# Separate schedules for start, full turns and end, and the attention scores of one layer in two row halves of the array

### What does this kernel compute?

```python
def _gat_heads(x, adj, W, a):                      # 4 heads of 256, then once more with 1 head
    Wh = jnp.einsum('bnf,hfo->bhno', x, W)
    f1 = jnp.einsum('bhno,ho->bhn', Wh, a[:, :O])
    f2 = jnp.einsum('bhno,ho->bhn', Wh, a[:, O:])
    e = f1[:, :, :, None] + f2[:, :, None, :]
    e = jnp.where(e > 0, e, LEAKY_ALPHA * e)
    e = jnp.where(adj[None, None] > 0, e, NEG_INF)
    attn = jax.nn.softmax(e, axis=-1)
    return jnp.einsum('bhnm,bhmo->bhno', attn, Wh)

def layer0(x):
    h = jax.nn.elu(_gat_heads(x, adj, W_heads, a_heads))
    h = jnp.transpose(h, (0, 2, 1, 3)).reshape(B, N, -1)
    out = jax.nn.elu(_gat_heads(h, adj, W_out[None], a_out[None])[:, 0])
    y = jnp.maximum(out @ w1 + b1, 0.0) @ w2 + b2 + out
    return layernorm(y) * ln_gamma + ln_beta

def layer1(h):                                     # 8 heads of 32
    q, k, v = [split_heads(h @ W.T + b) for W, b in ((Wq, bq), (Wk, bk), (Wv, bv))]
    scores = jnp.einsum('bhqd,bhkd->bhqk', q, k) / np.sqrt(32)
    attn = jax.nn.softmax(jnp.where(mask, -jnp.inf, scores), axis=-1)
    return merge_heads(jnp.einsum('bhqk,bhkd->bhqd', attn, v)) @ Wo.T + bo

x = layernorm(x + layer0(x))
x = layernorm(x + layer1(x))
```

### Which lines change?

All engines get written-out orders for the first turns (groups 0 to 6), new orders in the loop, and written-out orders for the end. In the loop a piece may run one turn earlier or later than the rest of its stage: `f_product` moves from stage X to A, the `gat` products from A to B, `gat2` from B to D, `x1_t`, `q` and `k` from D to C, `mha` and the probabilities' transpose of the second half from C to E. The loop makes 11 passes instead of 12. Each product's PSUM place is chosen anew. The preparation of the weights is cut into pieces and spread over the start, and the first weight transfer is in two halves. `add_scores` runs once for both pairs of heads: the first pair from rows 0 to 63, the second from rows 64 to 127, in turn, into two banks. For that `f_t` and `pick_r` hold the same sum in both halves, and `f_low` works on all 128 rows.

```diff
-    ("add_scores_0", "b6", "A", "leaky_0"), ("add_scores_1", "b5", "A", "leaky_1"),
-    ("proj", "b7", "E", "y2_ready"), ("qk_scores_0", "d0", "C", "qk_exp_0"), ("qk_scores_1", "d1", "C", "qk_exp_1"),
...
+    ("f_t", "b5", "A", "f_t_low"), ("gat_1", "d0", "B", "gat_ready_1"), ("gat2", "b7", "D", "gat2_ready"),
+    ("x1_t", "b4", "C", "x1_t_low"), ("add_scores_0", "b6", "A", "leaky_0"),
+    ("add_scores_1", "b5", "A", "leaky_1"), ("qk_probs_t_1", "d1", "E", "qk_pt_ready_1"),
+    ("gat_0", "d0", "B", "gat_ready_0"), ("q", "d1", "C", "q_ready"), ("k", "b5", "C", "k_ready"),
+    ("ffn1", "b7", "D", "hid_high"), ("qk_scores_0", "d0", "C", "qk_exp_0"),
+    ("qk_scores_1", "d1", "C", "qk_exp_1"), ("mha_t", "b6", "E", "mha_t_low"), ("h_t", "b5", "D", "h_t_ready"),
+    ("wh2_1", "b4", "B", "wh2_ready_1"), ("wh2_0", "b5", "B", "wh2_ready_0"), ("proj", "b7", "E", "y2_ready"),
+    ("ffn2", "b6", "D", "y_ready"), ("f2_t", "d0", "B", "f2_t_ready"), ("wh_0", "d1", "A", "wh_ready_0"),
+    ("add2_scores", "b5", "B", "add2_sum_f"), ("wh_1", "d0", "A", "wh_ready_1"),
+    ("p_t_0", "b5", "A", "p_t_ready_0"), ("v", "b6", "C", "v_ready"), ("p_t_1", "b4", "A", "p_t_ready_1"),
+    ("qk_probs_t_0", "d1", "C", "qk_pt_ready_0"), ("p2_t", "b7", "B", "p2_t_ready"),
 ]
...
-    FULL = LAGS["E"] + 3
-    TURNS = (NG - FULL) // 2
-    LOOPED = NG
-    assert FULL + 2 * TURNS == NG and x.shape[1:] == (P, F)
+    FULL = LAGS["O"] + 2
+    LAST = NG - 2
+    TURNS = (LAST - FULL) // 2
...
+        def loop(eng, body):
+
+            with eng.Fori(0, TURNS) as turn:
+                for u in range(2):
+                    it = Count(FULL + u, 2, turn)
+                    body({s: it.plus(-lag) for s, lag in LAGS.items()}, it)
...
-            def add_scores(hp, g, it):
-                pe.wait_ge(*read(f"add_scores_{hp}", it, g))
-                ps = at(f"add_scores_{hp}", g)
-                by_graph = ps[:, 0:512].rearrange("p (h b m) -> p b h m", h=2, b=G)
+            def add_scores(g, it):
+                for hp in range(2):
+                    pe.wait_ge(*read(f"add_scores_{hp}", it, g))
+                halves = [(hp, at(f"add_scores_{hp}", g), slice(hp * HALF, (hp + 1) * HALF)) for hp in range(2)]
                 for b in range(G):
-                    pe.matmul(by_graph[:, b], f_t[:, b, :], pick_r[:, 2 * hp:2 * hp + 2, :],
-                              start=(b == 0), stop=False, skip_group_check=True)
+                    for hp, ps, rows in halves:
+                        by_graph = ps[:, 0:512].rearrange("p (h b m) -> p b h m", h=2, b=G)
+                        pe.matmul(by_graph[:, b], f_t[rows, b, :], pick_r[rows, 2 * hp:2 * hp + 2, :],
+                                  start=(b == 0), stop=False, skip_group_check=True)
                 for h in range(2):
-                    mm = pe.matmul(ps[:, h * G * P:(h + 1) * G * P], pick_r[:, HA + 2 * hp + h, :],
-                                   f_t[:].rearrange("p b n -> p (b n)"), start=False, stop=True,
-                                   skip_group_check=True)
-                mm.then_inc(pe_done[f"add_scores_done_{hp}"], 1)
+                    for hp, ps, rows in halves:
+                        mm = pe.matmul(ps[:, h * G * P:(h + 1) * G * P], pick_r[rows, HA + 2 * hp + h, :],
+                                       f_t[rows].rearrange("p b n -> p (b n)"), start=False, stop=True,
+                                       skip_group_check=True)
+                mm.then_inc(pe_done["add_scores_done"], 1)
 
...
-            def body(g, live, it):
-                X, A, B, D, C, E = [stage in live for stage in "XABDCE"]
-                if it.first(1):
-                    keep_busy(3)
-                    pe.wait_ge(prepared["idents_ready"], 2)
-                    pe.wait_ge(prepared["mask_ready"], 1)
-                if it.first(3):
-                    pe.wait_ge(prepared["small_low"], len(small_w))
...
+            pe.wait_ge(prepared["wf_steps"], 6)
+            f_product(group[0], None)
+            out_scores(0)
+            pe.wait_ge(dve_done["f_t_low"], 1)
+            keep_busy(3)
+            add_scores(group[0], None)
+            pe.wait_ge(prepared["wh_low"], 2)
+            wh_product(1, group[0], None)
+            wh_product(0, group[0], None)
+            out_scores(1)
+            pe.wait_ge(dve_done["add_norm"], 1)
+            probs_transposed(0, group[0], None)
+            probs_transposed(1, group[0], None)
+            f_product(group[1], None)
+            gat_product(0, group[0], None)
+            gat_product(1, group[0], None)
+            pe.wait_ge(act_done["f_t_high"], 2)
+            pe.wait_ge(dve_done["f_t_low"], 2)
+            add_scores(group[1], None)
+            wh_product(0, group[1], None)
+            wh_product(1, group[1], None)
...
+            def body(g, it):
+                f_product(g["A"], it)
+                gat_product(1, g["B"], it)
+                gat2_product(g["D"], it)
+                x1_transposed(g["C"], it)
+                add_scores(g["A"], it)
+                qk_probs_transposed(1, g["E"], it)
+                gat_product(0, g["B"], it)
+                qk_product("q", wq_w, g["C"], it)
+                qk_product("k", wk_w, g["C"], it)
+                ffn1(g["D"], it)
+                qk_scores(g["C"], it)
+                mha(g["E"], it)
+                h_transposed(g["D"], it)
+                wh2_product(1, g["B"], it)
+                wh2_product(0, g["B"], it)
+                proj(g["E"], it)
+                ffn2(g["D"], it)
+                f2_transposed(g["B"], it)
+                wh_product(0, g["A"], it)
+                add2_scores(g["B"], it)
+                wh_product(1, g["A"], it)
+                pe.wait_ge(dve_done["add_norm"], g["A"].plus(1).value())
+                probs_transposed(0, g["A"], it)
+                v_product(g["C"], it)
+                probs_transposed(1, g["A"], it)
+                qk_probs_transposed(0, g["C"], it)
+                add2_probs_transposed(g["B"], it)
+
+            loop(pe, body)
+            last = [Count(NG - 1 - back) for back in range(8)]
+            for _, place, stage, last_read in PRODUCTS:
+                held[place] = (by_name[last_read], LAST - LAGS[stage])
+            f_product(last[2], None)
...
-                for c in (0, LOW):
+                for c in (0, LOW, HALF, HALF + LOW):
                     dve.tensor_copy(stage_f[:, :, c:c + 2 * HA].rearrange("p k (t h) -> p k h t", h=HA), scores)\
-                        .then_inc(prepared["head_scores_copied"], 1)
-                dve.wait_ge(prepared["head_scores_copied"], 2)
-                dve.tensor_copy(wf_w[:, :, 0:HALF], stage_f[:, :, 0:HALF]).then_inc(prepared["wf_high"], 1)
-                dve.wait_ge(prepared["wf_high"], 1)
-                dve.tensor_tensor(wf_w[:, :, HALF:P], stage_f[:, :, 0:HALF], wf_w[:, :, 0:HALF].bitcast(F32), ALU.subtract)\
-                    .then_inc(prepared["wf_parts"], 1)
+                        .then_inc(prepared["wf_steps"], 1)
+                dve.wait_ge(prepared["wf_steps"], 4)
+                dve.tensor_copy(wf_w[:], stage_f[:]).then_inc(prepared["wf_steps"], 1)
+                dve.wait_ge(prepared["wf_steps"], 5)
+                scores, high = [t[:].rearrange("p k (a r) -> p k a r", a=2) for t in (stage_f, wf_w)]
+                dve.tensor_tensor(high[:, :, :, 2 * HA:4 * HA], scores[:, :, :, 0:2 * HA], high[:, :, :, 0:2 * HA].bitcast(F32),
+                                  ALU.subtract).then_inc(prepared["wf_steps"], 1)
+
...
-                low = flat(f_t[LOW:LOW + 2 * HA], "b n")
-                dve.tensor_tensor(low, at("f_t", g)[LOW:LOW + 2 * HA, 0:G * P], low.bitcast(F32), ALU.subtract)\
-                    .then_inc(dve_done["f_t_low"], 1)
+                rows = flat(f_t[:], "b n")
+                dve.scalar_tensor_tensor(out=rows, in0=rows.bitcast(F32), scalar=low_rows[:, 0:1], in1=at("f_t", g)[:, 0:G * P],
+                                         op0=ALU.mult, op1=ALU.add).then_inc(dve_done["f_t_low"], 1)
...
+            def body(g, it):
+                y_scale(g["C"])
+                y1_rows(g["C"])
+                y1_moments(g["C"])
+                qk_sums(1, g["E"])
+                qk_normalise(1, g["E"])
+                x1_rows(g["C"])
+                f_low(g["A"])
+                gat(1, g["B"])
+                gat2(g["D"])
+                x1_low(g["C"])
+                leaky(1, g["A"])
+                gat2_low(g["D"])
+                gat_high_1(g["B"])
...
```

More of the change, by code:

```diff
@@ L264, in at @@
         def at(product, g):
-            place = g.turn is None and LAST_PLACES.get((product, g.base)) or PLACE[product]
+            place = g.turn is None and OTHER_PLACES.get((product, g.base)) or PLACE[product]
             return bank[place]
@@ L301, in upto @@
         def upto(name, g, part=1):
+            if g.turn is not None:
+                return g.plus(1).value()
```

(319 more changed lines are left out.)

1257 lines of the change are left out of this document (813 added, 444 removed), and 62 rows, old and new, of tables (LAST_PLACES, OTHER_PLACES, PRODUCTS).

### What did one profiled run look like?

How to read it: one execution, slowest core, us unless ns; L and a number is a source line. 1 busy time by engine, 2 the same in 40 slices (tenths; PEclk the granted TensorE clock), 3 DMA queues, 4 the chain that set the end, 5 groups by cost and what they waited for, 6 DMA issues and landing times.

```text
span 1105.2 us, 27666 instructions
## 1 busy us (share of the span) xinstructions
PE 1072.4 (97%) x9622; PEld 1003.5 (91%) x9622; DVE 972.0 (88%) x3404; ACT 879.2 (80%) x2736; POOL 361.0 (33%) x494
## 2 busy tenths in 40 slices
PE   8989999999999999999999999999999999999985
PEld 8878999999999999999999999999999999999975
DVE  4578888999998999998899999899999899998897
ACT  5558878878877888887887887887887788888676
POOL 1332333322333322333323233333233332233442
PEclk9999999999999999999999999999999999999999
DMA  8000000010000000000000000000000000000000
GB/s 279 20 20 21 21 30 2 29 30 30 29 28 13 16 28 28 28 28 27 1 28 28 28 28 28 0 28 28 28 28 28 7 21 28 28 19 20 1 21 30
DMA packets 27893, 32.37 MB, mean 29 GB/s; under 512 B 2710, under 2 KB 23450, under 8 KB 27594
## 3 DMA queue, kind: packets, MB, share of 16 engines
q1 hardware_dynamic: 27200, 31.47, 9.2%
q10 hardware_dynamic: 650, 0.34, 0.1%
HBM read 23.41 MB, written 8.39 MB: 29 GB/s over the span
## 4 chain that ended last, share of the span: by engine, by line
PE 91%; DVE 3%; ACT 3%; issue 1%; DMA 0%; POOL 0%; POOLq 0%; DVEq 0%; ACTq 0%
PE b L445 24%; PE d L436 16%; PE b L452 12%; PE d L615 11%; PE d L573 5%; PE b L436 4%; PE b L689 3%; PE d L484 3%; PE b L670 3%; PE b L563 2%; PE b L463 1%; PE b L466 1%; PE b L626 1%; PE b L533 1%; PE b L606 1%
## 5 line engine op out<-in xcount | busy, mean ns | idle before, releaser
L907 ACT ACTIVATE qk_p<-d,qk_max 128x128 f32<-128x128 f32 x480 | 171.3, 436 | 1.1 <-DVE qk_max L1368 1.1
L1222 POOL TENSOR_TENSOR h_res<-h_res,b_r 128x256 f32<-128x256 f32 x64 | 51.6, 826 | 309.9 <-ACT h_res L937 309.9
L907 ACT ACTIVATION_READ_ACCUMULATOR qk_p<-d,qk_max 128x1 f32 x480 | 132.8, 277 | 0.0
L615 PE MATMUL d<-add_pt,wh 128*128 128x128 f32 x1024 | 127.6, 278 | 0.5 <-issue 0.3
L615 PEld LDWEIGHTS d<-add_pt,wh 128*128 128x128 f32 x1024 | 119.1, 192 | 7.0 <-issue 6.3
L445 PE MATMUL b<-wo_w_high,gat_gp_high 128*128 128x258 f32 x504 | 123.8, 283 | 1.0 <-issue 1.0
L445 PE MATMUL b<-wo_w_low,gat_gp_high 128*128 128x258 f32 x504 | 123.8, 283 | 0.0
L1208 POOL TENSOR_TENSOR vare<-mv,eps 128x2 f32<-128x2 f32 x96 | 33.9, 353 | 273.8 <-DVE mv L1339 273.8
L1368 DVE CUSTOM_DVE_ANT_0 d<-d,mask 128x128 f32<-128x128 f32 x480 | 120.8, 326 | 0.3 <-issue 0.3
L1256 POOL TENSOR_TENSOR gat_gp_low<-gat_g,gat_gp_high 128x1024 fp32r<-128x1024 f32 x32 | 76.1, 2378 | 119.5 <-ACT gat_gp_high L997 119.5
L942 ACT ACTIVATE wh<-d 128x1024 f32<-128x1024 f32 x64 | 67.9, 1063 | 52.0 <-PE d L436 51.9
(11 more groups left out here) (249 smaller groups left out, 3532.2 us busy)
## 6 DMA issues: line engine op xcount, KB each, us to landing
x_in<-in_xT SPq DMA_DIRECT2D x32, 256.0 KB, 3.2
x_res<-in_x SPq DMA_DIRECT2D x32, 256.0 KB, 3.2
out_x<-out_s SPq DMA_DIRECT2D x31, 256.0 KB, 2.2
gat_g<-in_W_headsT SPq DMA_DIRECT2D x1, 1024.0 KB, 5.3
wh<-in_W_heads SPq DMA_DIRECT2D x2, 512.0 KB, 8.8
qk_p<-in_W_outT SPq DMA_DIRECT2D x1, 1024.0 KB, 10.4
shared<-in_W_out SPq DMA_DIRECT2D x1, 1024.0 KB, 12.7
qk_pt<-in_w SPq DMA_DIRECT2D x2, 256.0 KB, 9.0
```

Of the source, the lines that this page charges most:

```text
L615: mm = pe.matmul(ps[:, k * P:(k + 1) * P], wh[:, b, k * P:(k + 1) * P], add_pt[:, k // KC, b, :], start=True, stop=True)
L907: a = act.activation(qk_p[:, r, ob, b, :], at(f"qk_scores_{half}", g)[:, j * P:(j + 1) * P], ACT.Exp, bias=mx[:, j:j + 1], scale=-1.0, acc ...
```

### How fast was the old version?

| | before |
|---|---|
| time, median of 3 | 1107.18 us |
| the profiled execution's own time | 1107.02 us |
| its span | 1105.2 us |
| granted TensorE clock, mean | 0.999 |
| TensorE (PE) busy | 1072.4 us, 97% |
| weight load (PEld) busy | 1003.5 us, 91% |
| VectorE (DVE) busy | 972.0 us, 88% |
| ScalarE (ACT) busy | 879.2 us, 80% |
| GpSimd (POOL) busy | 361.0 us, 33% |
| TensorE's share of the chain that ended last | 91% |

### What did the forecast say?

The prediction took TensorE to bound the kernel: 1107 us, less 16 for the additive scores, 4 at the start and 2 at the end, plus 1 of new waits, gives 1086 us, between 1076 and 1097.

### Faster or slower?

Run time went up by 4.9%.

The changed kernel took 1160.86 us, the median of four runs (1155.54 to 1166.19), against 1107.26 us before: a ratio of 1.0487, 95% interval [1.0432, 1.0543]. It is 53.6 us slower, where 21 us less were forecast. The profiled execution took 1163.71 us, with a span of 1161.9 us.

What follows compares the result with a forecast made beforehand.

Steps and rivals of the forecast that it cites:

- TensorE bounds the kernel: From 240 to 1000 us TensorE, busy 755.96 of 760 us, sets the time; reordering alone wins at most 4 us.
- Two row halves side by side give 0.5 us a group, 16 us in all.: Additive scores on TensorE: paired matmuls fall from 1.12 to about 0.6 us a group, 16 us over 32 groups.
- Start 4 us won, end 2 us.: Smaller weight pieces win 4 of 11.5 idle us at the start; the new order wins 2 us at the end.
- 1 us of new waits in the loop: Loop: less VectorE slack and two score banks needed free together add 1 us to the kernel's time.
- the strongest rival: Loop cycle through VectorE and ScalarE outlasts TensorE's turn: 1 us wait in each of 32 groups, 1118 us; slower 0.04.

### Why was the prediction wrong?

**Main cause.** In the changed loop a chain closes over the turn, from one transpose of x1 on TensorE through ScalarE, VectorE and GpSimd to the next, and it is 34.2 us long, where a turn took 32.86 us before. One link of it is VectorE's scaling of the feed-forward rows, which ran at the same time as GpSimd's addition of a bias and took 1.81 us, where it takes 0.88 us by itself. With only that addition moved in GpSimd's order, and nothing changed on another engine, the kernel took 1119.85 instead of 1160.86 us: 41.0 of the 53.6 us lost. In the profiled executions the loop's 23 turns became 40.8 us shorter (806.0 to 765.2 us), in two parts. A turn at full clock fell from 34.25 to 33.27 us, which is the 0.93 us of the collision and makes 22.5 us. And TensorE's wait in the circle fell from 2.1 us in most turns to 1.3 us at most, and with that the granted clock stayed at 2.4 GHz in the loop, worth 18.2 us. In the changed kernel 12 of 23 turns had a stretch at 1.2 GHz, behind a wait of 2.1 us, and took 35.2 to 35.9 us; other turns with the same wait kept 2.4 GHz, and what decides between them stays open. The Trainium skill, "TensorE: Matmul & The Clock Gate", section "Part 1: The HAM clock gate (the "warmup" mystery)", says that the clock is gated by how busy the array has been. The trace agrees: with filler matmuls put into the wait the clock was 0.995 instead of 0.969 and no turn was of the long kind (1154.86 us).

**"TensorE bounds the kernel", so less work on it means a shorter turn: this failed, and the rest stood on it.** It was read from a busy time of 755.96 of 760 us in the middle of the kernel before. With 1.87 us of TensorE's work a turn left out of that kernel, its turn stayed at 32.86 us and its time at 1104.02 us; TensorE waited for VectorE's normalisation of the probabilities instead. The trace of that run has a second circle of 32.86 us, from one transpose of those probabilities to the next, through ScalarE's exponentials, a GpSimd addition and VectorE's normalisation. In the kernel before, its last link had 0.09 us to spare. TensorE's row was full, but another limit was as long, and in the new order the circle through x1 was longer than both.

**"Two row halves side by side give 0.5 us a group, 16 us in all."** The first half held: the 8 matmuls took 0.67 instead of 1.12 us, 0.45 us less, where 0.5 was said. The second half did not: put alone into the kernel before, they gave 1110.11 against 1107.15 us, no gain and 0.3% of loss, as the time won came back as waits.

**"Start 4 us won, end 2 us."** The fifth transpose of x1 starts 5.3 us later than before, and the end is 1.2 us longer. Neither was looked into by a run; both terms were guesses without a row. In the first 120 us the granted clock was 0.93, where it was 1.00 before, so the clock may have a part in the start; how much was not isolated.

**"1 us of new waits in the loop."** This is the term that was mis-sized: the loop lost 50 us, 32 from the longer chain and 18 from the clock. The way to it stood in the prediction as the strongest rival, a cycle through VectorE and ScalarE longer than TensorE's turn, at 1118 us, with a chance of 0.04 for slower. The mechanism was right but for GpSimd's part in it. The size, 1 us a turn, was less than half of the 2.2 us that the loop lost, and the chance was far too low: the diff moved pieces of six stages against each other, and nothing in the profile of before spoke of the slack in the new order.

**What the trials at mending it showed.** Each other order met another chain. The transpose of x1 placed two pieces later, which shortens TensorE's part of the circle by 1.6 us, made it 1216.41 us: ScalarE, in order, stood still for it up to 5.6 us a turn. VectorE's scaling placed ahead of its wait made it 1197.67 us, since ScalarE then waited 4 us a turn for the maxima behind it. VectorE's mean and variance of the feed-forward rows moved ahead of that wait gave 1126.29 us, and there too the scaling started no sooner (4.91 against 4.89 us behind the scores of the second attention); it had only come clear of GpSimd. With GpSimd's addition moved and the second collision in the circle removed as well, that of the normalisation with the second deviation, the kernel took 1121.12 us, no better than with the first alone: the normalisation met the addition instead.

**Open.** With the collision gone, 12.6 of the 53.6 us remain by the medians. In the profiled execution, the longest of its four (1123.83 us), it was 16.8 us: a turn of 33.27 against 32.86 us (9.4 us over 23 turns), 6.2 us at the start, 1.1 at the end. What makes the new start slower was not tried.

### What carries over to other kernels?

When engines work through fixed orders in a loop, look for the chain that comes back to its own start one turn later, and add up its links, those on engines that are hardly busy too; a change that moves pieces has to be judged by that sum, not by the fullest engine. Do not take a 99% busy row for a bound: ask what would happen to the turn if that engine's work shrank, and look for a second chain just behind. In such a circle check each link's length against the same instruction elsewhere: one that takes twice as long here had met GpSimd, and moving GpSimd's piece alone gave 41.0 us back. A move on a fuller engine wants the sum of the other engines' chains first: of three such moves one gave 34.6 us and two cost 37 and 56 us more.

### What was not expected of the hardware?

- An addition on GpSimd of 1.6 us, on an engine that is busy 36% of the span, cost the kernel 41.0 us (1160.86 to 1119.85) by where it stood.
- Collisions of VectorE with GpSimd, each with its time beside GpSimd and by itself: the scaling of y 1.81 instead of 0.88 us, the power of two columns 1.55 instead of 0.70, the normalisation of 1024 columns 1.75 instead of 1.23, the subtraction of 1024 columns 3.30 instead of 1.22.
- The same program had turns of 34.25 and of 35.85 us in runs of several in a row. How many are of which kind seems to differ from execution to execution: the four times lie 10.7 us apart, those with the addition moved 4.6 us, and the two longer ones (1163.71 and 1166.19 us) had a granted clock of 0.969 and 0.968, the two shorter ones (1158.01 and 1155.54) 0.985 and 0.980. That the mix makes the difference is a reading, as one execution alone was looked at in its turns.
- Two matmuls of 256 columns on 64 rows each, in different banks, ran side by side: 8 of them in 0.67 us against 1.12 us on all rows.
